# An indirect fetch that passes over the rows of unused expert jobs

## The chip, the cores and the metric

The kernel runs on all eight NeuronCores of one Trainium2 chip, one batch element of 512 tokens on each core, with no traffic between the cores. The metric is the time in microseconds of one execution, taken on the device, of the slowest core.

## The reference, cut to what matters

The reference is a two-layer network: an RWKV-like mixer with a mixture of experts, then two attention layers with a second mixture. Only the first mixture matters here. It computes every expert for every token and weighs the results by a one-hot of the two best scores:

```python
scores = xt @ Wg.T                                  # xt: tokens x 256, 8 experts
topk_scores, topk_idx = jax.lax.top_k(scores, 2)
gate = jax.nn.silu(jnp.einsum('td,ehd->teh', xt, W1))
up = jnp.einsum('td,ehd->teh', xt, W2)              # 704 hidden columns
y = jnp.einsum('teh,edh->ted', gate * up, W3)
out = jnp.einsum('te,ted->td', w, y)                # w: the two best scores, else 0
```

So 512 tokens x 2 choices = 1024 rows of work on each core are enough. How they fall on the eight experts depends on the data.

## The kernel before, in words

**Jobs.** The rows of work are sorted into jobs of 128 rows. Jobs 0 to 7 are the first 128 rows of experts 0 to 7. Rows past the first 128 of an expert go to seven spare jobs, 8 to 14, given out in the order of the experts: an expert with more than 128 rows takes one spare job, with more than 256 two. Seven is enough for any data, so as a rule some spare jobs at the end stay empty. Empty jobs are computed all the same: their token rows were zeroed in DRAM, and their results are read by nobody.

**Finding the slots (L632 to L680, VectorE).** `find_slots` counts the spare jobs that each expert takes, sums them up along the experts, and gives for each spare job the number of experts whose sum is not above the job's number (L670 to L673). That is the expert of the job; for an empty job it is 8, one past the last. L675 clamps it to 7 and multiplies by 128, L677 adds the partition number, and the result, rounded to whole numbers, is `weight_row`: the row of the weight tables (viewed as 8 x 128 rows) that partition p fetches.

**Weights.** Up weights (128 partitions x 11,264 B, 1408 KB a job) and down weights (128 x 6,144 B, 768 KB a job) lie in three buffers each, taken in turn. SyncE loads those of jobs 0 to 7 (L359, L364). GpSimd fetches those of jobs 8 to 14 with an indirect DMA for each (`gather_weights`, L490 to L501): it waits until TensorE is done with the up matmuls of job j-3, issues the up fetch (L494), waits until the down matmuls of job j-3 are done, issues the down fetch (L498), and goes on to the next job. Each fetch adds 16 to a semaphore when it has landed, and TensorE waits for that count ahead of the job.

**The job loop.** Two steps for each job, 30 in all, with an order written out by hand on every engine. TensorE in an even step s does the up matmuls of the first half of job s/2 (L1099), turns the tokens of job s/2+2 (L1141, which waits for their load), does down matmuls of the job before (L1132), and turns the hidden values (L1110). The odd step does the second half and adds key sums of the mixer (L1152). ScalarE applies SiLU (L880), copies (L887, L896) and brings a job's result y out of PSUM (L902); that copy waits until the store of the result two jobs back has landed. VectorE multiplies (L687) and in between runs the scans of the mixer (L710, L712, sums L717, products L697 and L724), and once, near step 20, centres the first half of the heads (L738 to L749).

**SyncE's queue.** In one order for all steps: the tokens of later jobs (L371), the values for the scans, replicated over 16 partitions by eight transfers of 64 KB for each pair (L388), the weights of jobs 3 to 7, the stores of y (L375), and at step 15 the second layer's down weights (L436, 1536 KB). These run on one hardware queue; GpSimd's indirect DMAs run on the software queue. Both are moved by the same 16 DMA engines of the core.

**After the loop.** GpSimd waits until all y are stored and gathers each token's two results (L508, eight indirect DMAs); then the second layer begins, in which TensorE sets the pace to the end.

Of the kernel before, what the change touches and what calls it, by code (L numbers as in the profile page):

```python
# [17 lines left out]
ALU = mybir.AluOpType  # L18
# [3 lines left out]
P = 128  # L22
# [6 lines left out]
E0, H0 = 8, 704  # L29
# [91 lines left out]
def layer_zero(nc, a, v_dram, xg_dram, yg_dram, keep):  # L121
    with ExitStack() as ctx:
        def sb(name, shape, dt=F32):
            return ctx.enter_context(nc.sbuf_tensor("b1_" + name, shape, dt))
# [66 lines left out]
        expert_f = sb("expert_f", [P, 2, NX_JOBS])  # L191
# [251 lines left out]
        @block.gpsimd  # L443
        def _(pool):
            pool.memset(dec_w1, 0.0).then_inc(zeroed, 1)
            pool.memset(dec_w2, 0.0).then_inc(zeroed, 1)
            pool.memset(eps[:], 1e-5 * 8.0 ** 2).then_inc(zeroed, 1)
            pool.memset(minus_half[:], -0.5).then_inc(zeroed, 1)
            pool.memset(ones[:], 1.0).then_inc(zeroed, 1)
            pool.memset(ones8[:], 1.0).then_inc(zeroed, 1)  # L450
            pool.iota(e_base[:], [[0, TT], [P, E0]], base=0, channel_multiplier=0,
                      allow_small_or_imprecise_dtypes=True).then_inc(zeroed, 1)
            pool.iota(e_spare[:], [[-P, E0]], base=(E0 - 1) * P, channel_multiplier=0,
                      allow_small_or_imprecise_dtypes=True).then_inc(zeroed, 1)
            pool.iota(job_row[:].rearrange("p j e -> p (j e)"), [[1, NX_JOBS], [0, E0]], base=0, channel_multiplier=0,
                      allow_small_or_imprecise_dtypes=True).then_inc(zeroed, 1)
            pool.iota(p_row[:], [[0, 1]], base=0, channel_multiplier=1,
                      allow_small_or_imprecise_dtypes=True).then_inc(zeroed, 1)
            pool.wait_ge(zeroed, 10)
            pool.affine_select(earlier[:], ones[:], [[1, P]], ALU.is_gt, 0.0, base=0, channel_multiplier=-1)\  # L460
                .then_inc(zeroed, 1)


            pool.wait_ge(var_made, 1)
            pool.tensor_tensor(rstd[:], var[:], minus_half[:], ALU.pow).then_inc(rstd_made, 1)

            def low_weight(what):
                pool.wait_ge(weight_h_made, SPLIT.index(what) + 1)
                high, low = split_to[what]
                pool.tensor_tensor(low, weights[what], high, ALU.subtract).then_inc(weight_l_made, 1)  # L470

            def low_dx():
                for c in range(C2):
                    pool.wait_ge(dx_h_made, c + 1)
                    pool.tensor_tensor(dx_l[:, c], dx[:, c], dx_h[:, c], ALU.subtract).then_inc(dx_l_made, 1)

            def low_mixed(i):
                pool.wait_ge(xf_h_made, C2 * i + 2)
                pool.tensor_tensor(xf_l[i % NX][:, 1], xf[i % NX][:, 1], xf_h[i % NX][:, 1], ALU.subtract).then_inc(xf_l_made[1], 1)

            def scatter_tokens(k):
                pool.wait_ge(routed, 3)
                pool.wait_ge(xn_made, TT)
                pool.wait_ge(xg_zeroed, 16 * 2)
                for t in range(TT):
                    pool.indirect_dma_start(
                        out=xg_dram, out_offset=bass.IndirectOffsetOnAxis(slot_id[:, k * TT + t:k * TT + t + 1], 0),
                        in_=xn_tok[:, t], in_offset=None).then_inc(scattered, 16)

            def gather_weights(j):  # L490
                row = bass.IndirectOffsetOnAxis(weight_row[:, j - E0:j - E0 + 1], 0)
                pool.wait_ge(routed, 4)
                pool.wait_ge(up_ps, 2 * (j - NW) + 2)
                pool.indirect_dma_start(out=up_w[:, j % NW].rearrange("p c n -> p (c n)"), out_offset=None,  # L494
                                        in_=a["ffn_up"].rearrange("e p c n -> (e p) (c n)"), in_offset=row)\
                    .then_inc(more_up_in[j % NW], 16)
                pool.wait_ge(down_ps, 2 * (j - NW) + 2)
                pool.indirect_dma_start(out=down_w[:, j % NW].rearrange("p m n -> p (m n)"), out_offset=None,  # L498
                                        in_=a["ffn_down"].rearrange("e p m n -> (e p) (m n)"), in_offset=row)\
                    .then_inc(more_down_in[j % NW], 16)  # L500

            def gather_outputs():
                pool.wait_ge(y_ps, NG)
                for n in range(2):
                    pool.wait_ge(y_stored[n], 16 * len(range(n, NJ, 2)))
                for t in range(TT):
                    for k in range(2):
                        pool.indirect_dma_start(  # L508
                            out=ysel[:, k, t], out_offset=None, in_=yg_dram,
                            in_offset=bass.IndirectOffsetOnAxis(slot_id[:, k * TT + t:k * TT + t + 1], 0))\  # L510
                            .then_inc(gathered[t], 16)

            low_weight("maa")
            low_weight("gate")
            low_dx()
            for what in SPLIT[2:]:
                low_weight(what)
            for i in range(len(MIX)):
                low_mixed(i)
                if i in (2, 3):  # L520
                    scatter_tokens(i - 2)
            for j in range(E0, NJ):
                gather_weights(j)
            gather_outputs()

            pool.wait_ge(var_made, 4)
            pool.tensor_tensor(rstd[:, 0:TT - 1], var[:, 0:TT - 1], minus_half[:, 0:TT - 1], ALU.pow)

        @block.vector
        def _(dve):  # L530
            own = Steps(dve, dve_own)
# [100 lines left out]
            def find_slots():  # L632
# [39 lines left out]
                own.settle()  # L672
                own.add(dve.reduce_sum(expert_f[:, 0], is_after[:], AX))  # L673
                own.settle()
                own.add(dve.tensor_scalar(expert_f[:, 1], expert_f[:, 0], float(E0 - 1), float(P), ALU.min, ALU.mult))  # L675
                own.settle()
                own.add(dve.tensor_scalar(expert_f[:, 0], expert_f[:, 1], p_row[:, 0:1], None, ALU.add))  # L677
                own.settle()
# [123 lines left out]
            for i in range(len(MIX)):  # L802
                mixed(i)
                if i == 0:
                    keep_counts()
                if i == 2:
                    find_slots()
                if i == 3:
                    low_tw()
# [1307 lines left out]
```

## Time and profile before

| what | value |
|---|---|
| median of 3 runs | 401.45 us (396.41 to 417.43) |
| the profiled execution, its own time | 397.96 us |
| its span, slowest core (core 4) | 396.2 us; the eight cores 385.1 to 396.2 us |
| TensorE busy in the span | 342.8 us (87%), 1928 matmuls |
| VectorE, ScalarE, GpSimd busy | 284.3 us (72%), 152.9 us (39%), 68.1 us (17%) |
| moved by DMA | 60.49 MB; hardware queue q1 42.09 MB, software queue q0 17.70 MB |

The span runs from the first to the last instruction of the slowest core; the execution's own time is 1.76 us longer. The page also draws the span in 40 slices of 9.9 us. In the row of the DMA engines the slices from about 60 to 188 us stand at 9 tenths or more; the job loop lies from about 65 to 225 us. A timeline row gives start and duration in us, engine, line, output and inputs, and in brackets how long the engine sat idle before it and what ended that.

### The profile page before, as it was taken

The page shows a single profiled execution, that of the slowest core. Times are in us where ns is not written, and L with a number is a line of the kernel's source. Part 1 is how long each engine was busy: PE and PEld are TensorE (multiplying, and loading weights), DVE is VectorE, ACT ScalarE, POOL GpSimd, SP SyncE. Part 2 cuts the span into 40 slices and gives each one's busy share as a digit, 9 for nine tenths or more (in the row PEclk, how much of TensorE's full clock was granted, in tenths as well). Part 3 has the DMA queues.
Part 4 walks back from the last instruction along what each step waited for, and adds up shares of the span by engine and source line. Part 5 has one row for each costly group of instructions (what it writes and reads, how often), then busy time and mean ns, then how long its engine had stood idle before and what let it go on. Part 6 is the DMA issues. An engine that isn't in the chain of part 4 may idle for free. (4 is left out here: it accounts for less than half of the span.)

```text
span 396.2 us, 5474 instructions; the slowest of 8 cores (385.1 to 396.2 us)
## 1 busy us (share of the span) xinstructions
PE 342.8 (87%) x1928; PEld 207.8 (52%) x1928; DVE 284.3 (72%) x453; ACT 152.9 (39%) x303; POOL 68.1 (17%) x75
## 2 busy tenths in 40 slices
PE   1797648999999999779999670799899999998996
PEld 0422213666666666466665460364444447776675
DVE  4899779999788999978884677479983442194112
ACT  1454343222222222202223540454765662557751
POOL 3373640000001222203310055220000000210000
PEclk9998888999999999969999956599999999999999
DMA  6997769899999999999546822000000000000001
GB/s 157 266 262 243 188 129 236 226 265 328 264 318 278 305 301 315 322 314 309 209 150 209 267 97 76 0 0 2 0 2 2 0 2 0 2 0 2 3 2 55
DMA packets 20860, 60.49 MB, mean 153 GB/s; under 512 B 6416, under 2 KB 11184, under 8 KB 18784
## 3 DMA queue, kind: packets, MB, share of 16 engines
q1 hardware_dynamic: 17616, 42.09, 38.7%
q0 software_dynamic: 2784, 17.70, 13.4%
q10 hardware_dynamic: 432, 0.34, 0.3%
q8 instruction: 16, 0.26, 0.3%
q14 instruction: 12, 0.10, 0.1%
HBM read 54.08 MB, written 6.03 MB: 152 GB/s over the span
## 5 line engine op out<-in xcount | busy, mean ns | idle before, releaser
L1099 PE MATMUL b_bank<-b_up_w,b_xgT 128*128 128x384 f32 (+2 forms) x300 | 81.1, 418 | 0.6 <-ACT b_xgT L896 0.6
L1099 PEld LDWEIGHTS b_bank<-b_up_w,b_xgT 128*128 128x128 f32 x300 | 52.8, 192 | 32.0 <-issue 14.0
L1132 PE MATMUL b_bank<-b_down_w,b_work 128*128 128x256 f32 x180 | 49.0, 402 | 1.2 <-ACT b_work L887 1.2
L880 ACT ACTIVATE b_work<-b_bank 128x384 f32<-128x384 f32 (+1 forms) x30 | 13.9, 464 | 71.3 <-PE b_bank L1099 71.3
L1683 ACT ACTIVATE b_prob<-b_bank 128x384 f32<-128x384 f32 (+1 forms) x72 | 35.4, 542 | 14.5 <-PE b_bank L1865 14.3
L710 DVE TENSOR_TENSOR_SCAN b_fwd<-consts,b_kv 128x512 f32<-128x512 f32 x32 | 38.8, 1213 | 0.0
L712 DVE TENSOR_TENSOR_SCAN b_bwd<-b_kv,consts 128x511 f32<-128x511 f32 x32 | 38.3, 1196 | 0.0
L1132 PEld LDWEIGHTS b_bank<-b_down_w,b_work 128*128 128x128 f32 x180 | 31.5, 194 | 10.3 <-issue 5.8
L1017 PE MATMUL b_bank<-b_work 128*128 128x512 f16 x66 | 21.7, 491 | 11.1 <-ACT consts L927 6.2
L1762 PE MATMUL b_bank<-b_xh,ffn 128*128 128x512 f16 x96 | 30.4, 379 | 0.0
L1861 PE MATMUL b_bank<-b_qT,b_kz 96*128 96x192 f16 (+4 forms) x128 | 27.3, 273 | 2.2 <-ACT b_prob L1683 2.0
L687 DVE TENSOR_TENSOR b_work<-b_work,b_bank 128x384 f32<-128x384 f32 (+1 forms) x30 | 15.2, 508 | 14.8 <-ACT b_work L880 14.8
L887 ACT ACTIVATE b_work<-b_bank 128x384 f32<-128x384 f32 x30 | 14.7, 490 | 28.1 <-PE b_bank L1110 23.7
L1865 PE MATMUL b_bank<-consts 128*128 128x128 bf16 (+1 forms) x128 | 23.9, 230 | 0.0
L1815 PE MATMUL b_bank<-ffn,b_hid 128*128 128x256 f32 x96 | 22.7, 382 | 0.0
L494 POOL DMA_INDIRECT b_up_w<-in_ffn_up,b_weight_row x7 | 9.6, 1374 | 67.8 <-PE b_bank L1099 65.9
L1017 PEld LDWEIGHTS b_bank<-b_work 128*128 128x128 f16 x66 | 7.3, 119 | 26.1 <-issue 15.5
L1861 PEld LDWEIGHTS b_bank<-b_qT,b_kz 96*128 96x128 f16 x128 | 12.3, 97 | 16.4 <-ACT b_prob L1683 11.0
L1877 PE MATMUL b_bank<-b_prob,b_v 128*32 128x64 f32 (+5 forms) x352 | 20.1, 325 | 0.4 <-ACT b_prob L1683 0.2
L498 POOL DMA_INDIRECT b_down_w<-in_ffn_down,b_weight_row x7 | 9.9, 1415 | 58.5 <-PE b_bank L1132 58.5
L717 DVE TENSOR_TENSOR b_fwd<-b_fwd,b_bwd 128x1024 f32<-128x1024 f32 x16 | 19.5, 1220 | 0.2
L1555 DVE RECIPROCAL b_den<-b_bank 128x16 f32<-128x16 f32 x8 | 2.1, 258 | 24.5 <-PE b_bank L1891 24.5
(256 smaller groups left out, 579.8 us busy)
## 6 DMA issues: line engine op xcount, KB each, us to landing
b_up_w<-in_ffn_up SPq DMA_DIRECT2D x8, 1408.0 KB, 11.9
b_v_rep<-scratch_v SPq DMA_DIRECT2D x128, 64.0 KB
b_down_w<-in_ffn_down SPq DMA_DIRECT2D x8, 768.0 KB, 13.6
b_v_rep<-in_ffn_up SPq DMA_DIRECT2D x4, 768.0 KB, 6.2
b_xg<-scratch_xg SPq DMA_DIRECT2D x15, 128.0 KB, 8.6
scratch_yg<-b_work SPq DMA_DIRECT2D x15, 128.0 KB
scratch_xg<-b_bwd SPq DMA_DIRECT2D x1, 1536.0 KB, 11.4
ffn<-in_ffn_down SPq DMA_DIRECT2D x1, 1536.0 KB
```

The costliest lines, as they stand in the source:

```text
L710: dve.tensor_tensor_scan(fwd[:, n % 2, j, :], w[:, c, :], kv[:, n % 2, j, :], 0.0, ALU.mult, ALU.add).then_inc(scanned, 1)
L712: dve.tensor_tensor_scan(bwd[:, j, T - 2::-1], kv[:, n % 2, j, T - 1:0:-1], w[:, c, T - 1:0:-1], 0.0, ALU.add, ALU.mult).then_inc(scanned, 1)
L717: dve.tensor_tensor(fwd[:, n % 2], fwd[:, n % 2], bwd[:], ALU.add).then_inc(summed, 1)
L1017: ins = pe.matmul(ps, ww, vv, start=first and n == 0, stop=last and n == 2)
L1099: ins = pe.matmul(ps[:, to:to + size], xgT[:, j % 2, c], up_w[:, j % NW, c, first:first + size], start=c == 0, stop=c == C2 - 1)
L1132: ins = pe.matmul(bank[6][:, 0:D], hidT[0:size, j % 2, m], down_w[0:size, j % NW, m], start=m == 0, stop=m == HT0 - 1)
L1683: act.activation(prob[i % 2][:, heads[0]:heads[0] + len(heads), 0:width], src, ACT.Exp, scale=0.25).then_inc(s["exp_out"], 1)
L1762: ins = pe.matmul(ps, w, v, start=first and n == 0, stop=last and n == 2)
L1815: ins = pe.matmul(bank[4 + t // 2][:, t % 2 * D:t % 2 * D + D], hid[:, m, cols], down1[:, m], start=n == 0, stop=n == MT1 - 1)
L1861: pe.matmul(ps, kz[0:R6, h, i * P:(i + 1) * P], qT[0:R6, 2 * j + h // 2, start:start + width], start=True, stop=False)
L1865: ins = pe.matmul(ps[:, 0:masked], identb, mask[:, 0:masked], start=False, stop=True)
L1877: ins = pe.matmul(bank[2][32 * h:32 * h + 32, lo:hi], v1[:, i, h], prob[i % 2][:, h, lo - start:hi - start], start=i == 0, stop=hi == T an ...
```

## The change

The expert number of the seven spare jobs is not clamped to 7 any more: the number 8 of an empty job gives the rows 1024 to 1151, one past the table. Both indirect fetches are told the last valid row, 8 x 128 - 1 = 1023, and that a row beyond it is no error but is passed over. Nothing else is changed: the number of instructions, the waits and the order stay.

```diff
@@ gather_weights
                 pool.indirect_dma_start(out=up_w[:, j % NW].rearrange("p c n -> p (c n)"), out_offset=None,
-                                        in_=a["ffn_up"].rearrange("e p c n -> (e p) (c n)"), in_offset=row)\
+                                        in_=a["ffn_up"].rearrange("e p c n -> (e p) (c n)"), in_offset=row,
+                                        bounds_check=E0 * P - 1, oob_is_err=False)\
                     .then_inc(more_up_in[j % NW], 16)
                 pool.wait_ge(down_ps, 2 * (j - NW) + 2)
                 pool.indirect_dma_start(out=down_w[:, j % NW].rearrange("p m n -> p (m n)"), out_offset=None,
-                                        in_=a["ffn_down"].rearrange("e p m n -> (e p) (m n)"), in_offset=row)\
+                                        in_=a["ffn_down"].rearrange("e p m n -> (e p) (m n)"), in_offset=row,
+                                        bounds_check=E0 * P - 1, oob_is_err=False)\
                     .then_inc(more_down_in[j % NW], 16)
@@ find_slots
-                own.add(dve.tensor_scalar(expert_f[:, 1], expert_f[:, 0], float(E0 - 1), float(P), ALU.min, ALU.mult))
+                own.add(dve.tensor_scalar(expert_f[:, 1], expert_f[:, 0], float(P), None, ALU.mult))
```

## Rows read from the trace of the kernel before

**Rows 1.** Cores: span from first to last instruction, mean granted TensorE clock.
```profile
core 3: 395.2 us, clock 0.943
core 4: 396.2 us, clock 0.940
core 5: 394.0 us, clock 0.952
...
core 7: 392.3 us, clock 0.961
```

**Rows 2.** Windows, core 4: length, busy PE, PEld, DVE, ACT, POOL; PEclk, DMA share, GB/s.
```profile
165.00:170.00 5.00, 1.41 (x5) 0.53 (x3) 5.00 (x7) 0.49 (x1) 0.00 (x0) 0.90 1.00 315
170.00:175.00 5.00, 4.53 (x13) 3.64 (x14) 4.86 (x8) 0.49 (x1) 0.00 (x0) 0.50 1.04 340
```

**Rows 3.** Timeline of TensorE, core 4, 163 to 171 us.
```profile
163.57 2.85 PE L1099 MATMUL b_bank<-b_up_w,b_xgT 128*128 128x384 f32 x8
170.47 0.66 PE L1141 MATMUL b_bank<-ident,b_xg 128*128 128x128 f32 x2 [4.05 <-issue]
```

**Rows 4.** DMA, core 4, 140 to 160 us: packets, MB, share; issues, us to landing.
```profile
q0 software_dynamic: 487, 3.92, 58.9%
q1 hardware_dynamic: 815, 2.21, 41.5%
...
b_xg<-scratch_xg SPq DMA_DIRECT2D x2, 128.0 KB, 26.5
```

**Rows 5.** Timeline of GpSimd, core 4, 153 to 190 us.
```profile
153.81 0.94 POOL L494 DMA_INDIRECT b_up_w<-in_ffn_up,b_weight_row  x1 [0.30 <-issue]
162.34 1.06 POOL L498 DMA_INDIRECT b_down_w<-in_ffn_down,b_weight_row  x1 [7.59 <-PE b_bank L1132]
...
179.29 1.12 POOL L498 DMA_INDIRECT b_down_w<-in_ffn_down,b_weight_row  x1 [14.66 <-PE b_bank L1132]
...
189.25 1.92 POOL L498 DMA_INDIRECT b_down_w<-in_ffn_down,b_weight_row  x1 [6.57 <-PE b_bank L1132]
```

**Rows 6.** Timeline of GpSimd, core 3, 161 to 198 us.
```profile
161.88 1.06 POOL L498 DMA_INDIRECT b_down_w<-in_ffn_down,b_weight_row  x1 [7.63 <-PE b_bank L1132]
...
171.94 0.94 POOL L498 DMA_INDIRECT b_down_w<-in_ffn_down,b_weight_row  x1 [7.81 <-PE b_bank L1132]
173.15 1.23 POOL L494 DMA_INDIRECT b_up_w<-in_ffn_up,b_weight_row  x1 [0.27 <-issue]
187.17 1.12 POOL L498 DMA_INDIRECT b_down_w<-in_ffn_down,b_weight_row  x1 [12.79 <-PE b_bank L1132]
...
197.13 1.92 POOL L498 DMA_INDIRECT b_down_w<-in_ffn_down,b_weight_row  x1 [7.23 <-PE b_bank L1132]
```

**Rows 7.** Timeline of GpSimd, core 5, 172 to 187 us.
```profile
172.23 0.94 POOL L498 DMA_INDIRECT b_down_w<-in_ffn_down,b_weight_row  x1 [8.18 <-PE b_bank L1132]
...
186.50 1.12 POOL L498 DMA_INDIRECT b_down_w<-in_ffn_down,b_weight_row  x1 [12.12 <-PE b_bank L1132]
```

**Rows 8.** Timeline of VectorE, core 4, near 42 us.
```profile
41.77 0.17 DVE L675 TENSOR_SCALAR b_expert_f<-b_expert_f 128x7 f32<-128x7 f32 x1
```

**Rows 9.** DMA, core 3, 160 to 180 us.
```profile
q0 software_dynamic: 644, 4.87, 71.9%
...
b_down_w<-in_ffn_down,b_weight_row POOLq DMA_INDIRECT x2, 11.2
```

**Rows 10.** Timeline of TensorE, core 3, near 179 us.
```profile
179.24 0.41 PE L1141 MATMUL b_bank<-ident,b_xg 128*128 128x128 f32 x2 [3.33 <-DMA b_xg<-scratch_xg]
```

**Rows 11.** Timeline of GpSimd, core 1, near 180 us.
```profile
180.04 4.15 POOL L498 DMA_INDIRECT b_down_w<-in_ffn_down,b_weight_row  x1 [9.54 <-PE b_bank L1132]
```

**Rows 12.** Waits, core 3, 60 to 230 us: us in total, times, longest.
```profile
PEld b_bank L1099 <- DMA b_up_w<-in_ffn_up,b_weight_row: 0.8, 1, 0.8
```

**Rows 13.** Windows as in Rows 2, core 2 and then core 3.
```profile
170.00:175.00 5.00, 5.00 (x24) 2.72 (x23) 4.97 (x7) 0.44 (x1) 2.24 (x2) 1.00 1.01 324
170.00:175.00 5.00, 5.00 (x21) 2.59 (x20) 4.86 (x8) 0.44 (x1) 2.17 (x2) 1.00 1.07 380
```

## The prediction

> **What bounds the kernel now.** I read the cores first. The metric is the slowest of them, and the four slowest lie within 4 us: 396.2, 395.2, 394.0 and 392.3 us [rows 1]. Nothing that helps one core alone can move the time by more than the step to the next. The profiled execution took 397.96 us, 1.76 us over its span; the median of the three runs is 401.45 us, 0.9% above it. The sum below is made against 397.96.
>
> Next I went through the job loop window by window for TensorE time that is lost. On core 4 TensorE is full until 165 us. Then it is busy for only 1.41 of 5 us, and in the next 5 us it is granted half the clock (0.50, the 1.2 GHz level), while the DMA engines stand at a share of 1.00 [rows 2]. The timeline shows the place: the up matmuls end at 163.57 + 2.85 = 166.42 us, and the next instruction, the turning of a later job's tokens, starts at 170.47 us [rows 3]. It waits for a token load of 128 KB that took 26.5 us from issue to landing [rows 4]. In those 20 us the software queue, all of it the spare jobs' weights, held 58.9% of the engines and moved 3.92 MB; the hardware queue with the token loads, the y stores and the replicated values had 41.5% and moved 2.21 MB [rows 4]. So the weights of the spare jobs crowd out small transfers that TensorE needs.
>
> What the stall costs is read from GpSimd: it issues a down fetch each time a job's down matmuls are done, so its starts are a clock of the loop. On core 4 the gap from 162.34 to 179.29 is 16.95 us, the next one, to 189.25, is 9.96 us [rows 5]. Lost: 7.0 us, 4.05 of them idle, the rest matmuls at the lower clock. On core 3: 187.17 - 171.94 = 15.23 us against 9.96 to 197.13, lost 5.3 us [rows 6]. On core 5: 186.50 - 172.23 = 14.27 us, lost 4.3 us [rows 7].
>
> **The change part by part.** The clamp: one VectorE instruction stays one, with one operation less. It took 0.17 us at 41.77 us [rows 8], more than 70 us ahead of the first fetch that uses its result; costed at nothing, and if all of it went, or as much again came, GpSimd's long wait for TensorE at the first fetch hides it.
>
> The check on the row number: the trace before has no fetch with one. From below, passing over all rows could make the 0.94 to 1.06 us of an issue [rows 5] shorter, which gains nothing since GpSimd sits idle for 7 us and more ahead of each down fetch. From above I take the longest fetch in any core's loop, 4.15 us on core 1 [rows 11]. The row it is nearest to is the plain fetch of about 1 us, the same instruction with the same 128 rows; I take no extra cost and keep 4.15 us for the rivals.
>
> The bytes. Whether a job is empty is in the data. I counted the reference's two best experts on its own inputs (seed 0). Experts with more than 128 rows, so spare jobs in use, on batch elements 0 to 7: 2, 3, 3, 5, 3, 4, 4, 4, and none above 256. With element n on core n, as the launch lists them, 28 of 56 spare jobs are empty. An empty job saves 1408 + 768 KB = 2.2 MB of traffic, on cores 0 to 7 for 5, 4, 4, 2, 4, 3, 3, 3 jobs.
>
> Only what is saved ahead of a stall counts. *Core 4*: job 11 is the first empty one; its up fetch was issued at 153.81 us [rows 5]. Job 10's fetches are still queued then; from the 3.92 MB in 20 us [rows 4], 196 GB/s, job 10's 2.2 MB occupy the queue some 11 us, to about 165 us. The hardware queue ran at 2.21 MB / 20 us = 110 GB/s, so what stood between 165 us and the landing at 170.47 is at most 0.6 MB; with the engines to itself, at the 315 GB/s that both moved together [rows 2], that takes 1.9 us. The tokens land at about 167 us, against 166.42 when they are wanted: 0.5 us of stall is left, too short for the low clock that followed the 4 us of idleness. Gain 6.5 of 7.0 us; core 4 ends at 389.7. VectorE is next: it was busy 5.00 of 5 us in the stall [rows 2], partly with head centring. Core 3 did that work too, ahead of its stall, and its gap there was 171.94 - 161.88 = 10.06 us [rows 6], so it hides behind TensorE.
>
> *Core 5* (and 6, 7): job 12 is the first empty one. The last fetch in use, job 11's down, is issued at about 162 us, as on core 3 [rows 6], one gap of the loop ahead of the 172.23 of core 5 [rows 7], and takes 11.2 us to land [rows 9], to about 173 us. The stall lies in the gap from 172.23 [rows 7], so most of 4.3 us goes: core 5 ends at 389.7 to 391. Core 7 cannot end later than 392.3 [rows 1].
>
> *Core 3* is the exception. Five jobs are in use, the first empty one is 13, and its up fetch was issued at 173.15 us [rows 6]. Ahead of it in the queue stands job 12's down fetch of 171.94 us, which takes 11.2 us [rows 9], to 183 us. TensorE's wait on core 3 ended at 179.24 us with the token load [rows 10]. So the relief comes after the stall. From below no gain, 395.2; from above all 5.3 us, 389.9. The nearest row is the landing at 183 us, so I take the low end, with 0.9 us for transfers of job 13 that some of the 16 engines had begun early: 394.3.
>
> **Sum.** Slowest core 394.3 (core 3), plus 1.76 = 396.0 us, 0.5% below 397.96. The gain on the other seven is hidden by core 3.
>
> **The rivals.**
>
> *Core 3 is relieved as well.* Cores may share a limit beyond their own engines: in the same stretch core 2 moved 324 and core 3 380 GB/s [rows 13], 704 together. If that is near a common ceiling, core 2, which skips from job 11 on, frees core 3. All stalls gone, the ends are core 3 389.9, core 4 389.2, core 5 389.7: time 389.9 + 1.76 = 391.7 us. Against: core 3 did reach 380 while core 2 moved 324, and its own queue order is unchanged. The Trainium skill (HBM Reference, Specifications (TRN2)) states a domain of about 716 GB/s shared by two cores, which speaks for this rival; the 704 above fits it, and by it core 3's gain would be the whole 5.3 us.
>
> *The rows are not passed over in the traffic,* or q1's backlog alone is enough for the stall: the time stays at 398.0 us. For it: q1 alone has 41.5% [rows 4] with 1536 KB of second-layer weights ahead of the late token load. Against: q0 has the larger part.
>
> *Checked fetches are slow, and it is slower.* The weights come just in time: once on core 3 TensorE waited 0.8 us for them [rows 12]. An up fetch is issued behind the down fetch of the job before, so x us more per fetch makes weights late by 2x in every round of three jobs; jobs 8 to 13 are two rounds, 4x in all. At 4.15 instead of 1.06 us [rows 11, 5], x = 3.09 and 4x = 12.4 us: 395.2 + 12.4 + 1.76 = 409.4 us, 2.9% slower. It decides against the change from x = 2.0 us on (4x = 8.0 us = 2%). Against: nothing makes a check of 128 numbers that long.
>
> **How the numbers follow.** Forecast 0.55; core 3 relieved too 0.18; nothing saved 0.17; slow checked fetches 0.06; something faster that I don't see 0.04. A measurement of this kernel tells about 2% from no change. Forecast and "nothing saved" are within it. 391.7 is 1.6% under the profiled time but 2.4% under the median shown, so 0.08 of its 0.18 counts as faster: faster 0.12, same 0.82, slower 0.06. The range reaches from 391 (the second case) to 402 (the runs shown stand up to 3.5 us above the profiled one where they agree, on top of 398.0).
>
> **What would show it.** After the change q0 should move on core 4 about 8.9 MB less; token loads near 144 us should land in well under 26.5 us; the gap of the down fetches on core 4 should be about 10.5 us and on core 3 still about 15. Core 3 should be the slowest. Fetches with many skipped rows that last over 3 us, or the same q0 bytes, would make me wrong, and so would a gap on core 3 near 10.

## The result, and the profile after

The changed kernel takes 394.13 us in the median of 20 runs (390.57 to 425.11), the kernel before in the same series 397.75 us (394.68 to 418.4). In some executions, whatever the kernel, the cores of one die show a lower granted clock and the time is some per cent longer; the ratios, median spans and counts of runs in this text leave those out (13 of the 20 runs of the changed kernel remain). The ratio is 0.9906, with a 95% interval of 0.9877 to 0.9935: 0.9% faster. The profiled execution took 392.81 us.

The cores of the changed kernel, span and mean granted clock (they answer to [rows 1]):

```profile
core 3: 385.4 us, clock 0.960
core 4: 387.3 us, clock 0.947
core 5: 390.4 us, clock 0.951
...
core 7: 391.1 us, clock 0.952
```

Core 7 is the slowest, and core 3 is among the fastest: its span is 9.8 us shorter than in [rows 1].

Each core's DMA says whether the change does what it says. The software queue over the whole span, cores 0, 3, 4 and 7 (packets, MB, share of 16 engines):

```profile
q0 software_dynamic: 2784, 6.56, 5.8%
q0 software_dynamic: 2784, 13.24, 10.9%
q0 software_dynamic: 2784, 8.79, 7.4%
q0 software_dynamic: 2784, 11.02, 8.9%
```

Before, it was 17.70 MB on every core. The difference is 11.14, 4.46, 8.91 and 6.68 MB: five, two, four and three empty jobs of 2.23 MB, the numbers that were counted from the routing. The number of packets is the same as before, 2784.

The windows of core 4 that answer to [rows 2]:

```profile
165.00:170.00 5.00, 5.00 (x26) 3.87 (x24) 4.90 (x8) 0.97 (x3) 0.00 (x0) 1.00 0.73 192
170.00:175.00 5.00, 5.00 (x22) 2.67 (x21) 4.97 (x7) 1.64 (x4) 2.97 (x2) 1.00 0.10 26
```

TensorE is full in both, at the full clock; the DMA share falls from 1.00 and 1.04 to 0.73 and 0.10. The stall of core 4 is gone. GpSimd's timeline shows what is left on core 3 (first three rows, answering to [rows 6]) and core 7 (last two):

```profile
168.45 1.97 POOL L499 DMA_INDIRECT b_down_w<-in_ffn_down,b_weight_row  x1 [7.05 <-PE b_bank L1134]
...
181.05 3.06 POOL L499 DMA_INDIRECT b_down_w<-in_ffn_down,b_weight_row  x1 [9.36 <-PE b_bank L1134]
...
191.00 1.45 POOL L499 DMA_INDIRECT b_down_w<-in_ffn_down,b_weight_row  x1 [5.64 <-PE b_bank L1134]
```

```profile
142.21 0.99 POOL L499 DMA_INDIRECT b_down_w<-in_ffn_down,b_weight_row  x1 [7.40 <-PE b_bank L1134]
...
156.37 1.70 POOL L499 DMA_INDIRECT b_down_w<-in_ffn_down,b_weight_row  x1 [10.97 <-PE b_bank L1134]
```

Core 3's long gap is 12.60 us, where it was 15.23 [rows 6]. Core 7 has one of 14.16 us at 142 us, ahead of the first fetch that it skips. All other gaps on all eight cores lie between 9.9 and 10.2 us. The seven down fetches leave six gaps. As a measure for the experiments I take, for each core of the profiled execution, the six gaps together less 60 us, and call it the core's sum: before, 2.4 to 7.1 us, mean 4.6; after, 0.2 us on six cores, 2.8 on core 3, 4.3 on core 7, mean 1.0. The mean falls by 3.6 us, and 0.9% of 397.75 is 3.7 us. That the two agree proves nothing: the time is that of the slowest core, and in two of the experiments below the mean falls by 4.4 us while the time falls by 1.6 to 1.7%, about 6.5 us.

### The profile page after: what moved, and what is told of

Its sections match the earlier page's. It is cut to its first block and busy times, and to the rows that moved or that the text cites. A ratio compares the mean times of both kernels' runs of the same rounds, so it can differ in the third digit from the quotient of the medians.

```text
span 391.1 us, 5488 instructions; the slowest of 8 cores (385.2 to 391.1 us)
## 1 busy us (share of the span) xinstructions
PE 338.8 (87%) x1928; PEld 205.9 (53%) x1928; DVE 284.9 (73%) x453; ACT 152.5 (39%) x303; POOL 69.4 (18%) x75
## 3 DMA queue, kind: packets, MB, share of 16 engines
q0 software_dynamic: 2784, 11.02, 8.9%
## 5 line engine op out<-in xcount | busy, mean ns | idle before, releaser
L1019 PE MATMUL b_bank<-b_work 128*128 128x512 f16 x66 | 19.6, 455 | 10.9 <-ACT consts L929 7.5
L494 POOL DMA_INDIRECT b_up_w<-in_ffn_up,b_weight_row x7 | 11.2, 1602 | 67.1 <-PE b_bank L1101 65.5
L699 DVE TENSOR_TENSOR b_kv<-consts,b_v_rep 128x1024 f32<-128x1024 f32 x16 | 21.2, 1324 | 0.0
L1863 PEld LDWEIGHTS b_bank<-b_qT,b_kz 96*128 96x128 f16 x128 | 12.3, 97 | 16.4 <-ACT b_prob L1685 11.1
L499 POOL DMA_INDIRECT b_down_w<-in_ffn_down,b_weight_row x7 | 10.2, 1462 | 53.6 <-PE b_bank L1134 53.6
```

The source lines that it names most:

```text
L699: dve.tensor_tensor(kv[:, n % 2], k[:, c].rearrange("p (o t) -> p o t", o=1).broadcast_to([P, VQ, T]), v_rep[:, n % VR], ALU.mult).then_in ...
L1019: ins = pe.matmul(ps, ww, vv, start=first and n == 0, stop=last and n == 2)
L1863: pe.matmul(ps, kz[0:R6, h, i * P:(i + 1) * P], qT[0:R6, 2 * j + h // 2, start:start + width], start=True, stop=False)
```

## The experiments

My theory was that the spare jobs' weights crowd the token loads and y stores, and that only bytes left out ahead of a stall help. The rivals: the checked form of the fetch itself; a limit shared by two cores (core 2 with 3 and 4 with 5 are taken as such pairs); the hardware queue's own backlog, that is, what waits on that queue whatever the other one does.

**The check alone.** The clamp is kept, the fetches get the check.

```diff
-                own.add(dve.tensor_scalar(expert_f[:, 1], expert_f[:, 0], float(P), None, ALU.mult))
+                own.add(dve.tensor_scalar(expert_f[:, 1], expert_f[:, 0], float(E0 - 1), float(P), ALU.min, ALU.mult))
```

> The clamp stays and both fetches are told the last valid row, so the check is made 128 times per fetch and never hits. Theory (the gain comes from the bytes left out): ratio to the kernel before 0.998 to 1.003, software queue 17.70 MB on every core, and the loop's stalls as before (gaps of the down fetches of 12 to 17 us near 170 to 185 us). Rival (the checked form of the fetch is itself faster or slower): ratio off 1 by over 0.4%, with issues on GpSimd that last longer or shorter by over 1 us.

Ratio 0.9979 (0.9947 to 1.0011): no difference that shows. The stalls are all there: the sums are 1.8 to 7.8 us, mean 5.2. The software queue of core 4 over the whole span, and then, from GpSimd's timeline, two gaps of its down fetches, 11.12 and 16.59 us:

```profile
q0 software_dynamic: 2784, 17.70, 13.7%
```

```profile
160.34 1.70 POOL L499 DMA_INDIRECT b_down_w<-in_ffn_down,b_weight_row  x1 [6.87 <-PE b_bank L1134]
171.46 0.99 POOL L499 DMA_INDIRECT b_down_w<-in_ffn_down,b_weight_row  x1 [8.09 <-PE b_bank L1134]
...
188.05 1.79 POOL L499 DMA_INDIRECT b_down_w<-in_ffn_down,b_weight_row  x1 [14.31 <-PE b_bank L1134]
```

The bytes are those of before. Over all cores the issue of a checked fetch takes GpSimd 0.98 to 2.05 us, but for one of 3.18 and one of 4.03; a plain one took 0.93 to 2.00 us, but for the one of 4.15 in [rows 11]. Some fetches are longer by up to 1 us when checked (job 11's down fetch on core 4: 1.70 us here, 1.06 in [rows 5]), and GpSimd's idle time ahead of the next down fetch takes it up. So the check costs no time that these runs can tell, and the gain of the change comes from the rows passed over.

**All rows passed over.** Every spare job, used or not, gets expert number 8, so the weights of the used jobs are left out too: the kernel no longer computes the reference, and is here for its time alone.

```diff
-                own.add(dve.tensor_scalar(expert_f[:, 1], expert_f[:, 0], float(P), None, ALU.mult))
+                own.add(dve.tensor_scalar(expert_f[:, 1], expert_f[:, 0], float(E0), float(P), ALU.max, ALU.mult))
```

> Every one of the seven jobs gets the expert number 8, so all 14 fetches pass over all rows and the used spare jobs compute on the weights that lie in the buffers (their results are wrong; the time is what counts). Theory (crowding of the hardware queue by the spare jobs' weights): no gap of the down fetches over 11 us after 140 us on any core, software queue about 2.1 MB, ratio 0.980 to 0.988; against the changed kernel 0.5 to 1.0% faster, since core 3 and the early stalls go too. Rival (what is left after the change comes from the hardware queue's own backlog or from the start of the loop): ratio as the changed kernel, 0.988 to 0.993, with gaps that remain.

Ratio 0.9829 (0.9763 to 0.9894, three runs). Each core's sum is 0.2 us: no stall is left anywhere. DMA of core 4 from 140 to 160 us, to be set against [rows 4]:

```profile
q1 hardware_dynamic: 1252, 3.16, 61.4%
q0 software_dynamic: 576, 0.00, 1.5%
...
b_xg<-scratch_xg SPq DMA_DIRECT2D x2, 128.0 KB, 5.8
```

Without the spare weights the hardware queue moves 3.16 MB instead of 2.21 in the same 20 us. The 1536 KB of second-layer weights are among them, in their old place in the queue, and a token load lands after 5.8 us instead of 26.5. The 576 packets of the rows passed over carry nothing and hold 1.5% of the engines.

**The last two jobs alone.** Jobs 13 and 14 are passed over on all cores, 8 to 12 fetched.

```diff
-                own.add(dve.tensor_scalar(expert_f[:, 1], expert_f[:, 0], float(P), None, ALU.mult))
+                own.add(dve.tensor_scalar(expert_f[:, 1, 0:5], expert_f[:, 0, 0:5], float(E0 - 1), float(P), ALU.min, ALU.mult))
+                own.add(dve.tensor_scalar(expert_f[:, 1, 5:7], expert_f[:, 0, 5:7], float(E0), float(P), ALU.max, ALU.mult))
```

> Jobs 13 and 14 are passed over on every core (two on core 3 as in the changed kernel), jobs 8 to 12 are clamped and fetched on every core (the used spare jobs are 12 at most, so nothing is lost). Every core then looks like core 3. Theory (only bytes that are left out ahead of the stall help; job 13's up fetch is issued near 173 us): gaps of 12 to 15 us remain on most cores, ratio 0.994 to 1.000. Rival (the last two matter as much as the others, per byte): 4.5 of the mean 7.8 MB saved, ratio 0.993 to 0.995 and gaps of 10 to 11 us.

Ratio 0.9971 (0.9935 to 1.0007). The sums are 3.8 to 8.0 us, mean 5.6: nothing of the stalls went, though each core moved 4.46 MB less. The ratio lies in the theory's range; its interval reaches into the rival's, so it is the gaps that decide, and they agree with the theory. Core 3, which skips the same two jobs here as in the changed kernel:

```profile
168.67 1.97 POOL L499 DMA_INDIRECT b_down_w<-in_ffn_down,b_weight_row  x1 [7.05 <-PE b_bank L1135]
185.04 1.79 POOL L499 DMA_INDIRECT b_down_w<-in_ffn_down,b_weight_row  x1 [13.14 <-PE b_bank L1135]
```

Its gap is 16.37 us, more than in [rows 6]. Job 13's fetches, the first that are passed over here, begin at 170.91 us, behind job 12's down fetch of 168.67 in the same queue. What is left out that late does not help.

**Only cores with at most three used jobs skip.** The cap on the expert number is 8 there and 7 elsewhere.

```diff
+                own.add(dve.tensor_scalar(spill[:, 2, 0:1], spill[:, 1, E0 - 1:E0], 3.5, -1.0, ALU.is_gt, ALU.mult))
+                own.settle()
+                own.add(dve.tensor_scalar(spill[:, 2, 1:2], spill[:, 2, 0:1], float(E0), None, ALU.add))
+                own.settle()
-                own.add(dve.tensor_scalar(expert_f[:, 1], expert_f[:, 0], float(P), None, ALU.mult))
+                own.add(dve.tensor_scalar(expert_f[:, 1], expert_f[:, 0], spill[:, 2, 1:2], float(P), ALU.min, ALU.mult))
```

> Rows are passed over only on cores that use at most three spare jobs (cores 0, 1, 2, 4); cores 3, 5, 6 and 7 clamp and fetch all. Core 3 shares its pair with core 2, core 5 with core 4; 6 and 7 are a pair in which nobody skips. Theory (each core's own 16 engines are the limit): cores 3 and 5 keep stalls like those of 6 and 7, 2.5 to 5.5 us each, and the time is set by them, ratio 0.995 to 1.002. Rival (the two cores of a pair share a limit): stalls on 3 and 5 fall to under half of those on 6 and 7, and their spans over the runs stand 2 us or more under those of 6 and 7.

Ratio 0.9935 (0.9895 to 0.9975), a little under the 0.995 that the theory gave at the least. The sums of cores 3 and 5, whose partners skip, are 6.1 and 7.0 us, above the 5.5 that the theory gave at the most; those of 6 and 7, where nobody skips, 5.1 and 4.3. Over 11 runs the median spans of 3 and 5 are 393.8 and 392.7 us, those of 6 and 7 389.2 and 392.5. The windows of core 2 and then core 3, 160 to 180 us (columns as in [rows 2]):

```profile
160.00:180.00 20.00, 20.00 (x91) 13.07 (x89) 19.83 (x23) 5.27 (x14) 5.67 (x4) 1.00 0.42 105
160.00:180.00 20.00, 15.94 (x66) 9.37 (x66) 17.87 (x21) 4.16 (x11) 5.33 (x4) 0.96 1.03 328
```

Core 2 fell to 105 GB/s, and core 3 moved 328 GB/s, hardly more than the 6.37 MB in 20 us, 318 GB/s, that it moved before while its partner was as busy as itself. The expected halving of the stalls on 3 and 5 did not come, and their spans are not the lower ones: the shared limit falls at this load. What these runs leave as the limit are each core's own 16 engines, at a share of 1.03 on core 3; no run tests that by itself.

**The second-layer weights later.** What the rival "the hardware queue's own backlog" had left open was the 1536 KB load at step 15. Two of SyncE's issues on core 4 of the kernel before, the second of them the token load that [rows 4] show:

```profile
143.16 0.63 SPq L436 DMA_DIRECT2D ffn<-in_ffn_down  x1
143.83 0.64 SPq L371 DMA_DIRECT2D b_xg<-scratch_xg  x1
```

The token load is issued right behind the 1536 KB, and 26.5 us later is 170.33 us, just ahead of the 170.47 at which TensorE goes on [rows 3]. Three kernels follow: the kernel before and the changed kernel, each with that load at step 24, and the changed kernel once more beside them. The edit is the same in both:

```diff
-                if s == 15:
+                if s == 24:
                     sp.dma_start(keep["down1"], a["ffn1_down"]).then_inc(consts1_in, 16)
```

> The kernel before, with all spare fetches, but SyncE issues the load of the second layer's down weights (1536 KB) at step 24 instead of 15. A job moves 2.2 MB of spare weights and 0.8 MB of values, tokens and y in 10 us, about 300 GB/s, which is what the engines carry (305 to 320 GB/s), so a backlog once made does not go away. Theory (the 1536 KB are the backlog that is made, the spare fetches only keep it from draining): gaps of the down fetches of 10 to 11 us on all cores, ratio 0.982 to 0.989, no worse than the changed kernel. Rival (the spare fetches alone crowd out the small transfers): gaps of 12 us or more on most cores, ratio 0.993 to 1.000.

> The changed kernel with the load of the second layer's down weights at step 24 instead of 15. Theory: no gap of the down fetches over 11 us on any core, core 3 (five spare jobs in use) among them, ratio 0.980 to 0.986, as with all rows passed over (0.983), and 0.4 to 1.0% under the changed kernel of the same call. Rival (core 3's stall and the early one of core 7 come from the spare weights in use alone): gaps of 12 us remain on core 3, ratio as the changed kernel.

> The changed kernel once more, on the chip of the two others, so that they can be compared: ratio 0.988 to 0.994; a stall of over 2 us on core 3 and at most on one or two other cores, the software queue at 6.56 to 13.24 MB by core as before.

Ratios to the kernel before, of the same call: 0.9837 (0.9805 to 0.9869) for the kernel before with the later load, 0.9828 (0.9792 to 0.9864) for the changed kernel with it, 0.9919 (0.989 to 0.9947) for the changed kernel alone. With the later load each core's sum is 0.2 us, whether or not rows are passed over. GpSimd on core 4 of the kernel before with the later load:

```profile
159.45 1.06 POOL L498 DMA_INDIRECT b_down_w<-in_ffn_down,b_weight_row  x1 [7.60 <-PE b_bank L1132]
169.52 0.93 POOL L498 DMA_INDIRECT b_down_w<-in_ffn_down,b_weight_row  x1 [7.77 <-PE b_bank L1132]
179.47 1.21 POOL L498 DMA_INDIRECT b_down_w<-in_ffn_down,b_weight_row  x1 [7.52 <-PE b_bank L1132]
```

The gap that was 16.95 us [rows 5] is 10.07, though all seven jobs are fetched. DMA of core 3 from 140 to 160 us, in the kernel before and then in the same kernel with the later load:

```profile
q0 software_dynamic: 443, 3.69, 59.2%
q1 hardware_dynamic: 741, 2.42, 40.6%
...
scratch_yg<-b_work SPq DMA_DIRECT2D x2, 128.0 KB, 17.3
b_xg<-scratch_xg SPq DMA_DIRECT2D x2, 128.0 KB, 24.3
```

```profile
q0 software_dynamic: 576, 4.46, 68.1%
q1 hardware_dynamic: 1170, 1.70, 33.2%
...
scratch_yg<-b_work SPq DMA_DIRECT2D x2, 128.0 KB, 6.3
b_xg<-scratch_xg SPq DMA_DIRECT2D x2, 128.0 KB, 9.2
```

The engines are as full, and the software queue has more of them, but the small transfers no longer stand behind 1536 KB on their own queue: the y stores land after 6.3 instead of 17.3 us, the token loads after 9.2 instead of 24.3. So the stall needs both: take away the spare weights (all rows passed over), or the large load in front of the small ones, and it is gone. The repeat of the changed kernel had stalls on core 3 (gap 14.39 us), core 7 (15.07 us) and a small one on core 4 (11.46 us), and core 3 was the slowest in three of five runs.

The kernel before with the later load beats the changed one, and passing over rows adds nothing to it that these runs can tell: 0.9828 against 0.9837, with intervals of 0.3 to 0.4% to either side.

## Why the prediction was right or wrong

- **Crowding by the spare weights**, read from the DMA rows: right that without them the stall goes (all rows passed over), but they are half the cause. The other half stood in the prediction as an argument for a rival, the 1536 KB ahead of the token load, and was given no price: with that load moved, all the weights are fetched and no gap exceeds 10.2 us.
- **The check at no cost:** right, 0.9979 with 1 in the interval. The rival of slow checked fetches needed 2.0 us more a fetch; it did not come. One sign that the prediction named against itself did: passed-over fetches of over 3 us, the up fetch of job 14 with 3.54 to 3.58 us on seven cores and job 13's down fetch on core 3 with 3.06 us. The sign was badly chosen: the gap in which the up fetches lie, and the one behind that down fetch, are no longer than 10.0 us, so nothing waits for them.
- **The bytes by core:** right to the second decimal, five, two, four and three jobs on cores 0, 3, 4 and 7, and core 4's 8.9 MB.
- **Cores 4 and 5:** gaps of 10.06 and 9.96 us where 16.95 and 14.27 stood; forecast about 10.5 on core 4. Right in this profile; in the repeat core 4 kept a gap of 11.46 us. The token loads were forecast to land in well under 26.5 us; core 4's landed 21.3 us after issue in the median from 140 to 160 us. The step that said how much remains in the queue was too hopeful: in this profile the loads came in time; in the repeat's gap TensorE stood idle for 0.62 us until up weights were there and for 0.46 us ahead of the turning of tokens.
- **Cores 6 and 7 like core 5:** right on core 6, wrong on core 7. It stalled in both profiles, once at 142 to 156 us, before its first empty job, where no row of the kernel before shows a stall. In the repeat it ended at 393.9 us, past the 392.3 that the prediction took as its latest. A core that has used jobs left keeps the crowding and the 1536 KB together. Why core 7 stalls and cores 5 and 6, with as many used jobs, do not in either profile is not shown.
- **Core 3 keeps its whole stall and sets the end at 394.3:** the mechanism holds (the last two jobs alone gave nothing; core 3 was the slowest in 7 of the 13 runs of the changed kernel, and in 1 of the 23 runs of the kernel before that were taken beside the first four experiments); the size did not hold. This is the term that was mis-sized: its median span over the 13 runs is 390.7 us, in the profiled one 385.4; in the five runs of the repeat it is 393.6. The base was one execution's: 395.2 us, where the median of core 3 over those 23 runs of the kernel before is 393.0. Three things were taken as fixed from it. The stall varies: it was a gap of 15.23 us before, 12.60 and 14.39 us in two profiles after. The start of the loop varies. The first up matmul of core 3, before and after, and of core 7 after:

```profile
65.01 2.82 PE L1099 MATMUL b_bank<-b_up_w,b_xgT 128*128 128x384 f32 x8 [0.56 <-ACT b_xgT L896]
```

```profile
60.52 2.82 PE L1101 MATMUL b_bank<-b_up_w,b_xgT 128*128 128x384 f32 x8 [0.56 <-ACT b_xgT L898]
```

```profile
65.08 2.82 PE L1101 MATMUL b_bank<-b_up_w,b_xgT 128*128 128x384 f32 x8 [0.56 <-ACT b_xgT L898]
```

  Core 3 started 4.5 us later before, which no part of the change touches; in the profile after, core 7 started that late. And the stretch behind the last down fetch varies: on core 3 it is 395.2 - 197.13 = 198.1 us before [rows 6] and 385.4 - 191.00 = 194.4 us after, and over the cores of all profiles on record 194.2 to 199.1. So of the 9.8 us that core 3's span fell, about 3.5 lie ahead of its first down fetch, 2.7 between the first and the last, where the stall is, and 3.7 behind. What makes the start and the end vary is not shown.
- **The sum:** 396.0 forecast, 0.5% under the profiled time; measured 394.13 in the median and 0.9% by ratio, within the range. That is no proof of the step on core 3, since the range also held the rival in which core 3 is relieved. The gain was not hidden by one fixed core: where the slowest of eight varying cores counts, taking the stall from six of them lowers the time even if two keep it.
- **The pair as a limit:** this rival falls. The Trainium skill (HBM Reference, Specifications (TRN2)) gives a domain of about 716 GB/s for two cores; here core 3 did not move noticeably more when its partner fell to 105 GB/s, so that limit did not bind at this load.

## What to carry to other kernels

Where small loads and stores wait behind a large load on one queue while a second queue keeps the engines full, look first at where the large load stands in the queue: moving one load here gave 1.6%, leaving out 44% of the second queue's traffic (28 of 56 jobs, on average 7.8 of 17.70 MB a core) 0.9%, and both together no more than the move. Bytes left out help only if they are left out ahead of the wait. For the slowest of several cores, read the spread over cores and runs before adding a gain to one core's time: the start of the loop, the stall and the stretch behind the loop here each differed by up to about 5 us from one profile of the same core to another.

## What the runs showed of the hardware

- A row passed over still makes a packet: 2784 packets on the software queue in both kernels. They are empty (1008 packets, 0.00 MB, on core 0 after from 160 to 200 us) and hold 1.1% of the engines there. The passed-over fetches in that stretch landed 2.1 us (up) and 3.0 us (down) after issue; with the hardware queue busy (all rows passed over, core 4, 140 to 160 us) they landed after 5.7 and 7.2 us. In the kernel before the fetches of core 4 took 14.2 and 11.1 us in the median of the whole execution. The waits on a passed-over fetch are met as for a full one: the loop runs on.
- A share of 1.0 on all 16 engines delayed small transfers by a few microseconds, and their place behind a large load by many more: y stores landed 2.0 us after issue with the load in front and the spare weights left out (core 4), 6.3 us with the weights and the later load, where the two queues held 68.1 and 33.2% of the engines (core 3), and 17.3 us with the weights and the load in front of them (core 3).
